# First spline job right behind chunk 0, with the attention work of the other chunks beside the first jobs

**Profile.** How to read it: one execution, slowest core, us unless ns; L and a number is a source line. 1 busy time by engine, 2 the same in 40 slices (tenths; PEclk the granted TensorE clock), 3 DMA queues, 4 the chain that set the end, 5 groups by cost and what they waited for, 6 DMA issues and landing times.

```text
span 495.9 us, 4020 instructions
## 1 busy us (share of the span) xinstructions
PE 406.0 (82%) x1036; PEld 188.7 (38%) x1036; DVE 435.3 (88%) x548; ACT 374.1 (75%) x535; POOL 36.1 (7%) x46
## 2 busy tenths in 40 slices
PE   3999978497995699799999999955999945565574
PEld 2334544365581444344444444421444411221221
DVE  4999979653336899999999999999999999999996
ACT  1572355436357989998899989988998899989980
POOL 9100013022311200000000000000000000000000
PEclk9999999799788599999999999998899999988979
DMA  8500000000000000000000000000000000000000
GB/s 314 227 0 2 0 0 0 2 0 1 0 0 1 1 0 1 0 0 1 0 1 0 0 1 0 0 0 21 0 0 0 0 0 22 1 0 21 0 1 22
DMA packets 3200, 7.93 MB, mean 16 GB/s; under 512 B 368, under 2 KB 2672, under 8 KB 2928
## 3 DMA queue, kind: packets, MB, share of 16 engines
q1 hardware_dynamic: 2608, 7.08, 3.7%
q10 hardware_dynamic: 576, 0.66, 0.5%
HBM read 6.69 MB, written 1.05 MB: 16 GB/s over the span
## 4 chain that ended last, share of the span: by engine, by line
PE 47%; DVE 36%; ACT 7%; issue 6%; DVEq 2%; DMA 1%; SPq 0%; ACTq 0%
PE ps L957 13%; PE ps L985 12%; DVE arena L1268 10%; DVE arena L1266 10%; DVE arena L1283 6%; PE ps L754 5%; PE ps L736 3%; DVE arena L1285 3%; PE ps L865 2%; PE ps L884 2%; ACT x L613 2%; DVE arena L1260 2%; PE ps L765 2%; DMA x<-in_x 1%; PE ps L317 1%
## 5 line engine op out<-in xcount | busy, mean ns | idle before, releaser
L985 PE MATMUL ps<-arena,w 128*128 128x512 f32 (+1 forms) x288 | 138.3, 628 | 46.9 <-DVE arena L1283 35.3
L985 PEld LDWEIGHTS ps<-arena,w 128*128 128x128 f32 x288 | 54.4, 197 | 130.3 <-issue 91.3
L1268 DVE SCALAR_TENSOR_TENSOR arena<-arena,kn 128x1024 f32<-128x1024 f32 x80 | 103.2, 1290 | 0.0
L586 ACT ACTIVATE arena<-arena 128x1024 f32<-128x1024 f32 x80 | 83.9, 1049 | 25.4 <-DVE arena L1260 23.5
L957 PE MATMUL ps<-arena,w 128*128 (+1 forms) x216 | 96.8, 610 | 5.7 <-ACT arena L656 3.2
L1266 DVE TENSOR_TENSOR arena<-arena 128x1024 f32<-128x1024 f32 x80 | 97.6, 1220 | 0.0
L587 ACT ACTIVATE arena<-arena,kn 128x1024 f32<-128x1024 f32 x80 | 90.7, 1133 | 0.0
L613 ACT ACTIVATE x<-arena,neg_knots 128x512 f32 (+1 forms) x128 | 84.4, 707 | 0.0
L1283 DVE SCALAR_TENSOR_TENSOR arena<-arena 128x1024 f32 (+1 forms) x60 | 73.3, 1222 | 3.2 <-DVE arena L1268 2.9
L957 PEld LDWEIGHTS ps<-arena,w 128*128 128x128 f32 x216 | 42.0, 195 | 60.2 <-issue 56.2
L1260 DVE TENSOR_SCALAR arena<-x,kn 128x1024 f32<-128x1024 f32 x60 | 48.6, 809 | 2.2 <-ACT x L613 2.2
(11 more groups left out here) (169 smaller groups left out, 367.2 us busy)
## 6 DMA issues: line engine op xcount, KB each, us to landing
w<-in_w SPq DMA_DIRECT2D x2, 2304.0 KB, 13.4
x<-in_x SPq DMA_DIRECT2D x4, 256.0 KB, 5.5
out<-t SPq DMA_DIRECT2D x4, 256.0 KB, 2.2
arena<-in_wa ACTq DMA_DIRECT2D x1, 288.0 KB, 5.4
arena<-in_wb SPq DMA_DIRECT2D x1, 256.0 KB, 6.3
consts<-in_consts ACTq DMA_DIRECT2D x1, 192.0 KB, 4.0
arena<-in_consts ACTq DMA_DIRECT2D x1, 136.0 KB, 6.6
vecs<-in_vecs ACTq DMA_DIRECT2D x1, 28.0 KB, 5.7
```

The source lines that it names most:

```text
L586: nc.scalar.activation(outer[:, g], neg[:, g], ACT.Square).then_inc(s_uv, 1)
L985: ins = nc.tensor.matmul(out_bank(c), w2[:, m, k, :], operand(n0 + m, k), start=(m == 0 and k == 0), stop=(m == MT - 1 and k == SLOTS - 1))
L1268: nc.vector.scalar_tensor_tensor(inner[:, g], neg[:, g], kn[:, 0:1], inner[:, g], ALU.add if g < NG - 1 else ALU.subtract, ALU.mult)\
```

**Starting point.**

- time, median of 3 runs: 498.01 us (497.68 to 498.28)
- the profiled execution's own time: 497.68 us
- its span: 495.9 us
- VectorE busy: 435.3 us, 88%
- TensorE busy (products): 406.0 us, 82%
- ScalarE busy: 374.1 us, 75%
- GpSimd busy: 36.1 us, 7%

**Reference program.**

```python
x = x + _L0_conv_ref(_gn(x), ...)              # (8, 128, 16, 16), group norm, gated channel attention
t = _to_tokens(x)                              # 2048 tokens of 128 channels
t = t + _L1_attn_ref(_ln_t(t), ...)
t = t + _L1_ffn_ref(_ln_t(t), ...)
x = _from_tokens(t, x)

# attention, per image of 256 tokens
att = softmax(einsum('bmc,bnc->bmn', q, k))
col = sum(att, axis=1);  scale = col / (EPS + col)
y = batch_norm((scale[..., None] * v) @ Wo + bo)
return relu(y) + x

# feed-forward: two spline layers, 128 -> 512 -> 128
def kan_layer(x, grid, w_base, w_spline):
    bases = b_splines(x, grid, K)              # 8 bases for each feature
    return silu(x) @ w_base.T + einsum('nig,oig->no', bases, w_spline)
```

**Modification.** Job 0 is now followed by two output tiles of chunk 0 (jobs 1 and 2), then chunk 1's hidden tile (job 3), then chunk 0's other two output tiles (jobs 4 and 5) and chunk 2's hidden tile (job 6). Chunk 0 goes through the attention block alone; the steps of chunks 1 to 3 are placed between the groups of jobs 1 to 6 on VectorE and ScalarE and between the products of the first tiles on TensorE. The layer norms subtract the mean in one product with a centring matrix, and factors are spread over the rows by products with the identity, where GpSimd had made diagonals. In jobs 0 to 5 VectorE makes the last clamp too. The affine part and the ReLU of the attention block's output move from ScalarE to VectorE. Twelve products whose results nothing reads stand on TensorE within job 0. Chunk buffers are no longer shared by pairs of chunks.

```diff
+FIRST_RAMP = 6
...
+        def ramped(n):
+
+            return not isinstance(n, int) or n >= FIRST_RAMP
+
+        def clamps_before(n):
+
+            return (NG - 1) * n + FIRST_RAMP if ramped(n) else NG * n
...
-                .then_inc(s_ln[j]["mean_ps"], 1)
-
         def ln_centre(eng, j, c, src):
-            eng.wait_ge(s_ln[j]["mean_ps"], c + 1)
-            nc.vector.tensor_tensor(chunk(xc, c), chunk(src, c), ps[:, LN_BANKS[j][c][0], :], ALU.subtract)\
-                .then_inc(s_ln[j]["centred"], 1)
+
+            nc.tensor.matmul(ln_bank(j, c, 0), centre_w[:, :], chunk(src, c), start=True, stop=True)\
+                .then_inc(s_ln[j]["centred_ps"], 1)
+
+        def ln_keep(eng, j, c):
+
+            eng.wait_ge(s_ln[j]["squared"], c + 1)
+            nc.vector.tensor_copy(chunk(xn, c), ln_bank(j, c, 0)).then_inc(s_ln[j]["kept"], 1)
+
...
+        def on_rows(out, columns):
+
+            for m in range(CH // P):
+                ins = nc.tensor.matmul(out[:, m * P:(m + 1) * P], columns[:, m:m + 1].to_broadcast([P, P]), ident,
+                                       start=True, stop=True)
+            return ins
+
+        def ln_bcast(eng, j, c):
 
             eng.wait_ge(s_ln[j]["inv"], c + 1)
-            nc.gpsimd.tensor_tensor(chunk(sq, c).rearrange("p (b n) -> p b n", n=P),
-                                    ident.unsqueeze(1).to_broadcast([P, CH // P, P]),
-                                    devs(c).unsqueeze(2).to_broadcast([P, CH // P, P]), ALU.mult).then_inc(s_ln[j]["diag"], 1)
-
-        def ln_bcast(eng, j, c):
-
-            eng.wait_ge(s_ln[j]["diag"], c + 1)
-            nc.tensor.matmul(ps[:, LN_BANKS[j][c][3], :], ones[:, :], chunk(sq, c), start=True, stop=True)\
-                .then_inc(s_ln[j]["bcast_ps"], 1)
+            on_rows(ln_bank(j, c, 1), devs(c)).then_inc(s_ln[j]["bcast_ps"], 1)
...
+            BESIDE = {0: {1: (lambda: qk_out(1),)},
+                      1: {0: (lambda: output_out(1),)},
+                      2: {0: (lambda: ln_square(act, 1, 1),), 1: (lambda: exps(2),), 2: (lambda: deviation(1),)},
+                      3: {0: (lambda: output_out(2), lambda: first_copy(2)), 1: (lambda: query_out(3, 0),),
+                          2: (lambda: first_copy(3),), 3: (lambda: query_out(3, 1), lambda: ln_square(act, 1, 2))},
+                      4: {1: (lambda: deviation(2), lambda: exps_of(3, 0)), 3: (lambda: exps_of(3, 1),)},
+                      5: {1: (lambda: output_out(3),)},
+                      6: {1: (lambda: ln_square(act, 1, 3),), 3: (lambda: deviation(3),)}}
+
+            def first_copy(m):
+
+                if m < MT - 1:
+                    act.wait_ge(s_h0ps, m + 1)
+                else:
+                    act.wait_ge(s_used, NG + 1)
+                nc.scalar.activation(hidden_features(m), ps[:, m, :], ACT.Copy).then_inc(s_h3, 1)
+
+            def after_first():
+                qk_out(2)
+                exp_table()
+                exps(1)
...
+                job(0, chunk(xn, 0), BESIDE[0])
+                after_first()
+                first_copy(0)
                 act.wait_ge(s_zx, NC)
-                job(0, chunk(xn, 0), beside_first)
+                act.wait_ge(s_h3, 1)
+                job(FIRST_OUTPUTS[0], hidden_features(0), BESIDE[1])
+                first_copy(1)
+                act.wait_ge(s_h3, 2)
+                job(FIRST_OUTPUTS[1], hidden_features(1), BESIDE[2])
                 act.wait_ge(s_ln[1]["done"], 2)
-                job(hidden_tile(1), chunk(xn, 1))
-                first_h_jobs()
-                act.wait_ge(s_ln[1]["done"], NC)
-                with act.Fori(2, NC) as c:
-                    job(hidden_tile(c), chunk(xn, c))
+                job(hidden_tile(1), chunk(xn, 1), BESIDE[3])
+                for m in (2, 3):
+                    act.wait_ge(s_h3, m + 1)
+                    job(FIRST_OUTPUTS[m], hidden_features(m), BESIDE[2 + m])
+                for c in range(2, NC):
+                    act.wait_ge(s_ln[1]["done"], c + 1)
+                    job(hidden_tile(c), chunk(xn, c), BESIDE.get(hidden_tile(c), {}))
...
+            pe.wait_ge(s_cw, 1)
+            attended(0)
+            attended(1)
+            centre(0)
+            attended(2)
+            centre(1)
+            ln_var(pe, 0, 0)
+            attended(3)
+            ln_bcast(pe, 0, 0)
+            centre(2)
+            qk(0)
+            ln_var(pe, 0, 1)
+            scores1(0)
+            ln_bcast(pe, 0, 1)
+            centre(3)
+            values(0)
+            key_sums(0)
+            ln_var(pe, 0, 2)
+            key_scales(0)
+            ln_var(pe, 0, 3)
+            centre2(0)
             ln_bcast(pe, 0, 2)
-            qkv(1)
-
-            pe.wait_ge(s_ln[0]["done"], 3)
-            ln_var(pe, 0, 3)
-            scores1(0)
+            ln_var(pe, 1, 0)
+            ln_bcast(pe, 0, 3)
+            ln_bcast(pe, 1, 0)
+            qk(1)
+            qk(2)
             scores1(1)
...
+            def beside_first(m):
+
+                if m == 0:
+                    values(1)
+                    key_sums(1)
+                elif m == 1:
+                    key_scales(1)
+                    scores1(2)
+                    centre2(1)
+                elif m == 2:
+                    ln_var(pe, 1, 1)
+                    values(2)
+                    key_sums(2)
+                    ln_bcast(pe, 1, 1)
+                else:
+                    key_scales(2)
+                    pe.wait_ge(s_ln[1]["done"], 2)
+                    query(3, 0)
+
+            def beside_outputs(m):
+
+                if m == 0:
+                    pe.wait_ge(s_q1, 7)
+                    query(3, 1)
+                    centre2(2)
+                elif m == 1:
+                    ln_var(pe, 1, 2)
+                    scores_of(3, 0)
+                elif m == 2:
+                    ln_var(pe, 1, 3)
+                else:
+                    ln_bcast(pe, 1, 3)
+
+            def beside_second(k):
+
+                if k == 1:
+                    pe.wait_ge(s_e, 2 * BC * 3 + 2)
+                    scores_of(3, 1)
+                elif k == 2:
+                    ln_bcast(pe, 1, 2)
+                elif k == 3:
+                    values(3)
+                elif k == 5:
+                    key_sums(3)
+                elif k == 7:
+                    key_scales(3)
+                elif k == 8:
+                    centre2(3)
...
+            def stay_busy(n):
+
+                for i in range(n):
+                    nc.tensor.matmul(ps[:, MT - 1, :], w1[:, 0, 0:P], w1[:, 0, :], start=True, stop=True)
 
             def first_hidden():
 
+                pe.wait_ge(s_ln[0]["done"], 3)
+                stay_busy(3)
                 for m in range(MT):
-                    for k in range(SLOTS):
+                    order = list(range(SLOTS))
+                    if m == 0:
+                        order = order[1:] + [0]
+                    for i, k in enumerate(order):
                         operands_ready(0, k)
-                        ins = nc.tensor.matmul(ps[:, m, :], w1[:, k, m * P:(m + 1) * P], operand(0, k), start=(k == 0),
-                                               stop=(k == SLOTS - 1))
+                        ins = nc.tensor.matmul(ps[:, m, :], w1[:, k, m * P:(m + 1) * P], operand(0, k), start=(i == 0),
+                                               stop=(i == SLOTS - 1))
+                        if m == 0 and k in (2, 4, 6):
+                            stay_busy(3)
                         if m == MT - 1 and k % GB == 0:
                             ins.then_inc(s_used, 1)
                     if m < MT - 1:
                         ins.then_inc(s_h0ps, 1)
+                    beside_first(m)
...
+            def first_output(m):
+
+                n = FIRST_OUTPUTS[m]
+                for k in range(SLOTS):
+                    operands_ready(n, k)
+                    ins = nc.tensor.matmul(out_bank(0), w2[:, m, k, :], operand(n, k),
+                                           start=(m == 0 and k == 0), stop=(m == MT - 1 and k == SLOTS - 1))
+                    if k % GB == 0:
+                        ins.then_inc(s_used, 1)
+                beside_outputs(m)
+
             first_hidden()
+            first_output(0)
+            first_output(1)
             hidden(1, hidden_tile(1))
-            output(0, output_tile(0))
+            first_output(2)
+            first_output(3)
...
                 dve.wait_ge(s_bps, c + 1)
                 dve.wait_ge(s_v1, c + 1)
-                if c >= 2:
-
-                    dve.wait_ge(s_yr, c - 1)
-                nc.vector.tensor_tensor(sv[c % 2], v1[c % 2], ps[:, sets(c, 1), :], ALU.mult).then_inc(s_sv, 1)
+                nc.vector.tensor_tensor(v1[c], v1[c], l1_bank(c, 0), ALU.mult).then_inc(s_sv, 1)
+                dve.wait_ge(s_sv, c + 1)
+                nc.vector.tensor_scalar(v1[c], v1[c], bn[:, 2:3], bn[:, 3:4], ALU.mult, ALU.add).then_inc(s_yr, 1)
 
```

(62 more changed lines are left out.)

**After the run.** New time over old: 1.0193, so slower.

The changed kernel takes 507.41 us (median of 4 runs, 506.84 to 507.76) against 497.85 us for the kernel before: a ratio of 1.0193, 95% interval 1.0178 to 1.0208. It is 9.6 us slower. The profiled execution has a span of 506.0 us, before 495.9 us.

A forecast was written before the change was run, and what follows sets the result against it. VectorE was taken to set the pace from the first spline job on, ScalarE close behind. Idle time removed, clamps, affine work, ScalarE waiting and drained pipeline: -17.5 + 4.9 + 1.6 + 2 + 5.5 = -3.5 us, so 494.5 us (487.5 to 500.5).

The forecast's parts named there:

- The start of the first job: Before the spline jobs: chunk 0 running through alone starts the first job's distances at about 126 us, 25 us earlier.
- The 17.5 us of idle time that I saw disappear: Ahead of the first job: about 17.5 us of VectorE's idle time go, some 7 us of its work moving later.
- More work on VectorE: Six jobs' last clamps add 4.9 us to VectorE, four affine operations of the ReLU 1.6 us.
- The term of 2 us in the sum: Beside the jobs: ramps leaving ScalarE make room for exponentials and table loads, but not enough everywhere: 2 us of waiting.
- The drained pipeline between jobs 0 and 1: Job 1 needs job 0's hidden features, so the pipeline drains and refills once: about 5.5 us of idle time.
- the twelve products whose results nothing reads stand in TensorE's waits and cost nothing: Within job 0 on TensorE: the twelve unused products fall in its waits, at no cost.
- The way to a slower kernel that I had named as the strongest: TensorE's in-order products for chunk 1 or 2 stall VectorE two or three times, 3 us each: 502 us; slower overall 0.22.

**Why the prediction was wrong.**

I forecast 494.5 us, 3.5 us faster, with a range of 487.5 to 500.5 us. It was 507.41 us, 9.6 us slower. The main cause: VectorE's idle time was not removed, it was moved behind the start of the spline jobs, where it grew. Ahead of the first job VectorE's idle time fell from 47.8 to 34.5 us, but behind its start it rose from 12.8 to 31.3 us, and VectorE had 4.9 us more work. Those three, -13.2 + 18.5 + 4.9, are the difference of the spans (10.1 us). My forecast for the same three was -17.5 + 7.5 + 6.5. Of the 18.5 us, 7.4 us are one gap between jobs 0 and 1, 9.2 us are longer waits for ScalarE elsewhere and 2.9 us longer waits for TensorE, less 1.0 us of short gaps between VectorE's own passes.

Point by point:

- The start of the first job, forecast for about 126 us: 129.4 us, so 21.5 us earlier and not 25, and 8.3 us of VectorE's work moved behind it, not 7. The 17.5 us of idle time that I saw disappear were 13.2 us. Right in kind, 4 us too much. Part of that can be spread: in profiles of kernels with the same code up to there, the first job began between 126.8 and 129.6 us.
- More work on VectorE, forecast 4.9 us for clamps and 1.6 us for the affine passes: 4.9 us in all. The six clamps cost 4.9 us (53.5 us of clamps for 48.6), the affine passes 2.2 us, and other passes were 2.2 us shorter. About right, and of little weight: with the last clamp of jobs 1 to 5 back on ScalarE the kernel took 506.9 us, since VectorE's idle time grew by 3.2 us where its work fell by 3.4 us.
- The term of 2 us in the sum, for VectorE waiting on a ScalarE that I held to be relieved by the clamps (ramps) that left it: this step failed. It was 9.2 us. In the list of waits behind the first job's start, VectorE's waits for ScalarE went from 4.1 us in the kernel before to 20.7 us (12.6 + 4.9 + 1.8 + 1.4); 7.4 us of these are the gap between jobs 0 and 1, and the other 13.3 us stand against the 4.1. I had named the table loads and put 2 us on them and all the rest. The exponentials and square roots of chunks 1 to 3 stand between SiLUs and squares, and each change of table is 1,283 ns: 18 loads instead of one, 23 us. Eight of them can't be seen in the diff: the loop over jobs 7 to 10 is entered with the square root's table and turns with the SiLU's, so each turn loads twice. One SiLU ahead of that loop gave 504.9 us; with all but one of the 18 loads taken out (identity passes for the exponentials and square roots of chunks 1 to 3) it was 501.4 us, 6.3 of the 9.6 us by the medians. In the profiles, whose spans differ by 6.2 us, only 3.9 us lie behind the start of the jobs; 2.3 us lie ahead of it, where nothing was changed. And without these loads VectorE's waits for ScalarE were still 15.0 us: the loads make 5.7 us of their growth by 16.6 us. The rest is the gap and ScalarE being late for other reasons, such as 2.5 and 1.4 us at the start of the loop over jobs 7 to 10, which this experiment left in place.
- The drained pipeline between jobs 0 and 1 (job 1 reads what comes out of job 0), forecast 5.5 us: 7.4 us in the trace (1.4 + 5.5 + 0.5). Right in kind. But as a price it is smaller: with job 1 freed from job 0's result the kernel took 505.3 us, 2.2 us less, because VectorE then waited 3.1 us for chunk 1's key sums.
- That the twelve products whose results nothing reads stand in TensorE's waits and cost nothing: wrong for three of them. The last three run from 148.8 to 151.4 us, over the end of job 0's last pass (149.7 us), and hold up the last three of the nine products whose result job 1 needs: these start 1.7 us behind that pass, and 0.1 us behind it without the unused ones. Without the twelve the first clamp of job 1 waited 4.0 us in place of 5.5, and the kernel took 504.8 us; the two intervals of the ratio (1.0117 to 1.0194 and, for the changed kernel, 1.0178 to 1.0208) overlap, so the gain of 1.8 us is likely and not certain.
- The way to a slower kernel that I had named as the strongest, TensorE's ordered steps holding VectorE back in two or three stalls of 3 us, was there (VectorE's waits for TensorE grew from 2.8 to 5.7 us, 2.1 us of them at chunk 3's maxima), but it was the smaller part of what went wrong as the kernel stands. It comes forward when the rest is cured: with the loads, the dependence and the unused products all taken out, the kernel took 499.9 us (ratio 1.0045), and VectorE still idled 24.2 us behind the start of the jobs, 12.1 us of it for TensorE (4.7, 3.2 and 1.4 us for its steps of the attention block) and 7.0 us for ScalarE; this profiled execution was 2.1 us shorter than the median. With the clamps back on ScalarE too it took 498.5 us, a ratio of 1.0017 (0.9996 to 1.0038).

So the loss is made good by these four removals together, within what the measurement can tell. The three without the clamps add up to 10.3 us by their single values and gave 7.4 us together; the uncertainty of the sum is about as large as that shortfall, but the traces show waits that change their owner, as the 3.1 us for the key sums did. How the remaining 11.4 us of additional idle time (24.2 - 12.8) divides among single steps of chunks 1 to 3 was not isolated.

The error behind the error is the bookkeeping. I priced the idle time that went away in the old stretch and let the moved steps cost only their busy time in the new one. A chain of dependent steps carries its waits with it, and in a stretch where three engines each run in order, a wait of one stops the jobs of all.

**What to carry to other kernels.**

When dependent steps are moved from an idle stretch into a full one, price the waits between them there, engine by engine, and not only the busy time; if the engine that sets the pace must wait in the middle of a job for a product or an activation, the jobs behind it wait too. Count ScalarE's table loads for the new order, in loops above all: enter a loop with the table that it ends with, by a one-element pass of the right function ahead of it (here 2.7 us). Don't take the loads' busy time for their price: 17 of them, 21.8 us of ScalarE, gave 3.9 to 6.3 us. Work put on an engine to keep its clock up must end before the next result is due, or it is a delay (here 1.7 us ahead of three products).

**What was new about the hardware.**

- A loop on ScalarE that is entered with another table than the one it ends with had two loads of 1,283 ns in every turn, and ScalarE was busy for 59.8 of 60 us there.
- A table load took 1.28 us from the end of the pass before it to the start of the pass behind it, and no more.
- Twelve unused products held TensorE's granted clock at 1.00 from 130 to 150 us; without them it was 0.87 and 0.96 in the two halves. Both are near the upper of its two levels (2.4 GHz), and the kernel was no slower for it.
- VectorE's copy out of the accumulators (128x512) took 0.69 us, as long as the subtraction that it replaced, so the centring in TensorE saved VectorE no work. The chain did get shorter, by the centring, the factors spread in TensorE and the new order together, which no run tells apart: from the first residual sum to chunk 0's scaling it took 6.4 us (97.75 to 104.18) where it had taken 8.1 us (97.18 to 105.24).
